# Three halves instead of two for the one-hot vectors of a recommendation model

### Which function is being tuned?

```python
e = jnp.stack([tbl_0[ids[:, 0]], ..., tbl_25[ids[:, 25]]], axis=1)
combined = jnp.concatenate([dense_features[:, None, :], e], axis=1)
interactions = jnp.einsum('bfd,bgd->bfg', combined, combined)
z = interactions[:, iu, ju]            # the pairs above the diagonal
h = jnp.concatenate([z, r_dense_features], axis=1)
h = jnp.maximum(h @ W_top1 + b_top1, 0.0)     # 479 -> 512
h = jnp.maximum(h @ W_top2 + b_top2, 0.0)     # 512 -> 256
y = h @ W_top3                                # 256 -> 1
```

### Which lines change?

The room for one-hot vectors grows from eight chunks, two halves, to twelve, three halves. A pick's halves take the three places in turn. The first half of pick `pn` now waits until pick `pn - 2` has ended; its second half waits until the first half of pick `pn - 1` has been used. The comparisons and matmuls are the same.

```diff
+OR = 3
...
-        onehot = sb("onehot", [P, VC, CW], F32R)
+        onehot = sb("onehot", [P, OR * HALF, CW], F32R)
...
+        def onehot_place(pn, c):
+
+            return (2 * pn + c // HALF) % OR * HALF + c % HALF
...
-                        mm = nc.tensor.matmul(ps_t[:, n % 2, 0:CW], tables[k][part][:, c * D:(c + 1) * D], onehot[0:VP, c, :],
+                        mm = nc.tensor.matmul(ps_t[:, n % 2, 0:CW], tables[k][part][:, c * D:(c + 1) * D], onehot[0:VP, onehot_place(pn, c), :],
                                               start=(c == 0 and part == 1), stop=(c == VC - 1 and part == 0))
...
-                    if c == 0 and pn:
+                    if c == 0 and pn >= 2:
+
+                        dve.wait_ge(tp_ready, place[picks[pn - 2]] + 1)
+                    elif c == HALF and pn:
+
                         dve.wait_ge(onehot_used, pn)
-                    elif c == HALF and pn:
-                        w = picks[pn - 1]
-                        dve.wait_ge(tp_ready, place[w] + 1)
-                    last = nc.vector.tensor_scalar(onehot[0:VP, c, :], ids_k,
+                    last = nc.vector.tensor_scalar(onehot[0:VP, onehot_place(pn, c), :], ids_k,
                                                    row_id[0:VP, c:c + 1], None, ALU.is_equal)
```

### Where does the old version spend its time?

How to read it: one execution, slowest core, us unless ns; L and a number is a source line. 1 busy time by engine, 2 the same in 40 slices (tenths; PEclk the granted TensorE clock), 3 DMA queues, 4 the chain that set the end, 5 groups by cost and what they waited for, 6 DMA issues and landing times.

```text
span 372.8 us, 13639 instructions
## 1 busy us (share of the span) xinstructions
PE 333.3 (89%) x5904; PEld 302.9 (81%) x5904; DVE 252.1 (68%) x735; ACT 144.2 (39%) x259; POOL 247.7 (66%) x266
## 2 busy tenths in 40 slices
PE   0567778998899999999999999999999999999996
PEld 0556567997798998899988998899889988899884
DVE  1899998788779458865779368845867276922320
ACT  2345443444343443433443334333443434333232
POOL 3777776677777777777777767777677777770100
PEclk9999999999899999999999999999999999999999
DMA  7999642454536235442626245532653264423500
GB/s 232 287 281 268 187 120 68 137 142 109 148 89 161 69 105 139 87 146 74 173 78 169 70 129 120 138 79 77 162 165 73 73 169 101 94 64 70 88 17 2
DMA packets 67797, 46.23 MB, mean 124 GB/s; under 512 B 52159, under 2 KB 59343, under 8 KB 67738
## 3 DMA queue, kind: packets, MB, share of 16 engines
q1 hardware_dynamic: 54156, 16.05, 19.9%
q0 software_dynamic: 8272, 16.85, 16.6%
q10 hardware_dynamic: 5310, 12.45, 10.2%
HBM read 39.58 MB, written 5.76 MB: 122 GB/s over the span
## 4 chain that ended last, share of the span: by engine, by line
PE 79%; DVE 10%; issue 5%; ACT 2%; DMA 2%; ACTq 1%; DVEq 0%
PE ps_t L416 39%; PE ps_m L476 12%; PE ps_g L455 12%; DVE onehot L644 8%; PE ps_m L489 7%; PE ps_t L430 7%; DMA ids_b<-in_ids_rows 2%; PE ps_g L450 2%; ACT xt L546 1%; PE ps_m L497 1%; ACTq L582 1%; DVE table_lo L652 1%; ACT w_hi L587 0%; ACT h L601 0%; ACT table_hi L530 0%
## 5 line engine op out<-in xcount | busy, mean ns | idle before, releaser
L391 POOL DMA_INDIRECT x<-in_tbl,idx x256 | 245.7, 960 | 87.4 <-issue 73.1
L644 DVE TENSOR_SCALAR onehot<-ids_b,row_id 125x256 fp32r<-125x256 int32 x608 | 191.6, 384 | 80.0 <-PE ps_t L416 72.6
L416 PE MATMUL ps_t<-onehot,table_lo 125*128 125x256 f32 x608 | 158.1, 298 | 28.6 <-DVE table_lo L652 13.2
L416 PE MATMUL ps_t<-onehot,table_hi 125*128 125x256 f32 x608 | 148.9, 282 | 0.0
L416 PEld LDWEIGHTS ps_t<-onehot,table_lo 125*128 125x128 f32 x608 | 115.6, 190 | 38.7 <-issue 19.9
L416 PEld LDWEIGHTS ps_t<-onehot,table_hi 125*128 125x128 f32 x608 | 116.1, 191 | 0.2
L546 ACT COPY xt<-ps_t 128x256 f32<-128x256 f32 x80 | 54.4, 679 | 135.0 <-PE ps_t L416 135.0
L455 PEld LDWEIGHTS ps_g<-xt 128*27 128x27 f32 x3584 | 41.0, 105 | 16.4 <-issue 14.7
L455 PE MATMUL ps_g<-xt 128*27 128x27 f32 x3584 | 50.2, 193 | 3.7 <-issue 2.3
L557 ACT COPY xt<-ps_t 128x512 f32<-128x512 f32 (+1 forms) x68 | 48.4, 711 | 1.1 <-PE ps_t L430 1.1
L430 PE MATMUL ps_t<-ident,x 128*128 128x128 f32 x256 | 39.8, 275 | 0.0
(11 more groups left out here) (50 smaller groups left out, 197.3 us busy)
## 6 DMA issues: line engine op xcount, KB each, us to landing
ids_b<-in_ids_rows ACTq DMA_DIRECT2D x16, 640.0 KB
arrived<-in_tbl SPq DMA_DIRECT2D x12, 448.0 KB
z_scratch<-zs SPq DMA_DIRECT2D x56, 87.8 KB
x<-in_tbl,idx POOLq DMA_INDIRECT x256
arrived<-z_scratch SPq DMA_DIRECT2D x32, 58.5 KB
dn<-in_dense_cols ACTq DMA_DIRECT2D x8, 128.0 KB, 2.3
arrived<-z_scratch SPq DMA_DIRECT2D x15, 52.0 KB
arrived<-in_w_pairs SPq DMA_DIRECT2D x1, 702.0 KB
```

What stands on the lines that cost most here:

```text
L391: pool.indirect_dma_start(x[:, n % XR, i, :], None, table, bass.IndirectOffsetOnAxis(ap=idx[:, v * TPP + tl, f:f + 1], axis=0))\
L416: mm = nc.tensor.matmul(ps_t[:, n % 2, 0:CW], tables[k][part][:, c * D:(c + 1) * D], onehot[0:VP, c, :], start=(c == 0 and part == 1), sto ...
L644: last = nc.vector.tensor_scalar(onehot[0:VP, c, :], ids_k, row_id[0:VP, c:c + 1], None, ALU.is_equal)
```

### How long did it take before?

| | |
|---|---|
| Median of 3 executions | 373.97 us (373.83 to 376.12) |
| The profiled execution's own time | 374.57 us |
| Its span | 372.8 us |
| TensorE matmuls, busy | 333.3 us, 89% of the span |
| VectorE, busy | 252.1 us, 68% |
| ScalarE, busy | 144.2 us, 39% |
| GpSimd, busy | 247.7 us, 66% |
| TensorE in the chain that ended last | 79% |
| VectorE in that chain | 10% |

### Did it help?

New time over old: 0.989, so faster.

The changed kernel takes 370.80 us (median of 6 executions, 369.36 to 372.45), the kernel before beside it 374.14 us (6 executions, 373.57 to 376.99). The ratio is 0.989, with a 95% interval of 0.985 to 0.993: between 0.7% and 1.5% faster. In the kernel after, the comparisons stand at L652, the picks at L423, ScalarE's copies of picks at L553.

The account below looks back on a forecast made before the run. VectorE was taken to bound 19 to 54 us and TensorE 97 to 338 us. Savings of 1.3 us from listed waits and 0.5 us from middle phases, 1.8 us off 373.97, gave 372.2 us, within 370.0 to 375.0.

Parts of the forecast that it names:

- listed waits for one-hot vectors: TensorE's waits between 55 and 345 us, 3.6 us on matmuls and 1.8 us on weight loads; 1.3 us counted saved.
- waits in the middle phases: One-hot vectors delayed by the split of the interactions in six phases; 1.6 us at most, 0.5 us counted saved.
- the longest wait: TensorE's 1.6 us wait, put down to splitting the first layer's weights, itself waiting for ScalarE; claimed to stay.
- From 19 to 54 us: VectorE is busy throughout this stretch without idle time, so the added room cannot start anything sooner.
- The strongest way to a slower kernel: Earlier comparisons hold VectorE when interaction blocks need evicting; TensorE waits about 0.3 us in seven phases, giving 376 us.

Follow-up runs that it names:

- old waits and earlier copy: Against the kernel before: three places with its old waits, ScalarE's rounding copy of the first layer's weights two picks earlier; 374.96 us, ratio 1.0021 (0.9991 to 1.0051).
- changed again: The changed kernel, unaltered, run again beside the kernel before on the chip of its parts; 371.49 us, ratio 0.9924 (0.9905 to 0.9943).
- changed and earlier copy: The changed kernel with ScalarE's rounding copy of the first layer's weights two picks earlier, against the kernel before; 370.47 us, ratio 0.9896 (0.9852 to 0.9941).
- two parts: Against the kernel before, new waits in the first two pairs of tiles only, 374.50 us, and in the six later pairs only, 372.25 us.

### Why was the prediction right in its outcome and wrong in both its terms?

The forecast was 372.2 us, 1.8 us below before, most likely within 1%. Measured were 370.8 us and a ratio of 0.989 (0.985 to 0.993). The direction holds, the time lies inside the range of 370.0 to 375.0 us, and the size is larger than was forecast: a little over 1%, though the interval reaches below 1%. The forecast added up two savings, 1.3 us of listed waits for one-hot vectors and 0.5 us of waits in the middle phases. The first came out too large and the second too small. That the errors had opposite signs, so that the time still fell into the range, is luck.

**The main cause.** The change pays ahead of the first-layer blocks, in the six later pairs of tiles. There VectorE splits the interactions (about 2 us of casts and subtractions) between two one-hot vectors, and with two halves it could not get ahead before the split. In the third of these phases it came back at 200.30 us and had the first half done at 201.62 us; TensorE began the pick 0.15 us later, after 0.52 us of idle time. With three halves VectorE is back at 198.83 us, and TensorE starts the pick at 200.41 us without idle time. Of the 1.36 us that this is sooner, 0.77 us were there at the pick before, and 0.6 us were gained in this phase. Not every phase gained so much: in the one before it the pick went from 160.52 to 158.57 us, but 1.84 of these 1.95 us were there at the pick before, and TensorE still idled 0.47 us. With the new waits in the six later pairs alone the kernel saved 2.0 us (0.9 to 3.0) of the 2.8 us (2.1 to 3.6) that the whole change saved on that chip. With three places and the old waits it saved 0.2 us (-0.7 to 1.1), so neither the larger buffer nor its addresses do it.

The traces give the same size. From the transposes near 99 us, behind the split of the first layer's weights, to the last product, by the timelines:

| Waits in the later pairs | us in each trace | mean |
|---|---|---|
| old (before; old waits; new in the first pairs only; old waits and earlier copy) | 270.40, 270.23, 270.91, 271.26 | 270.70 |
| new (in the later pairs only; changed; changed again; changed and earlier copy) | 269.41, 268.46, 268.49, 269.15 | 268.88 |

The difference of the means is 1.8 us. One of the old and two of the new include a part of a stretch near 98 us in which TensorE's granted clock was at its lower level, told below; counted from the pick after it, where no such stretch is left, it is 1.9 us. TensorE's idle time ahead of and within the six picks behind a split adds up to 1.98, 3.18, 2.69 and 2.15 us with the old waits and to 0.97, 1.00, 0.64 and 1.15 us with the new ones. The means, 2.50 and 0.94 us, put 1.6 us of the gain there.

**The term for the middle phases was too small.** The forecast saw this wait, priced it at six times 0.27 us, 1.6 us at most, and then counted 0.5 us. The runs show 1.6 to 2.0 us. Two errors made it small. The 0.27 us came from a single phase, while the six phases idled 0.26, 0.27, 0.52, 0.16, 0.45 and 0.32 us, 1.98 us in all; and nothing in the profile gave a reason to count only a third of the 1.6 us. All six bear the label "issue" in the profile of the kernel before, so they were not in the 3.6 + 1.8 us that the list of waits puts down to one-hot vectors. In the kernel with three places and the old waits one of them is labelled "issue" (0.50 us) and another, in the same place of another phase, as a wait for the comparisons (0.50 us).

The Trainium skill, page "Perfetto Trace Analysis", section "Optimization Strategy", says that a gap that repeats on the engine that should be saturated can mean that there isn't enough room for the next buffer. The traces agree in part: the gap stood in all six phases of the kernel before, 1.98 us in all, and came to 1.00 us in the changed one. But with the room alone, and VectorE's old waits, it stayed (3.18 us).

**The term for the listed waits was too large.** Between 55 and 345 us TensorE waited 5.4 us for one-hot vectors. The forecast took the longest wait, 1.6 us, as fixed and a third of the other 3.8 us as saved, 1.3 us. The waits near 60 us did go as it assumed: counted from the first pick, the picks there started 0.7 and 1.1 us sooner in the changed kernel's trace. But the new waits in the first two pairs alone saved 0.3 us (-0.7 to 1.2). The step that failed is the one that treated the longest wait, behind the split of the first layer's weights, as a fixed cost that "stays". It is the end of a chain from an earlier pick through ScalarE's eviction and copy to VectorE's subtraction, 7.8 us from pick to pick in every trace that has the copy in its old place. What is gained within the chain is paid back at its end: the pick within it started 0.9 us sooner, and the wait grew from 1.56 to 2.79 us. With ScalarE's copy moved two picks earlier and the new waits, TensorE's wait fell to 1.00 us and the chain's stretch to 6.0 us.

The chain doesn't take the lead with which it is entered. In the trace with new waits in the first two pairs alone, that lead was 1.9 us over the one with three places and old waits, at the chain's start and at its end. It fell by 1.2 us on the way to the next pick, where TensorE's granted clock was at its lower level, behind a wait of 2.72 us; with the copy moved earlier, behind a wait of 1.00 us, the clock stayed at its upper level. A stretch at the lower level cost 1.3 us there. The forecast had no term for it. How much of the early lead the lower clock takes in the median execution stays open, as no run changed the clock alone.

**What held.** From 19 to 54 us nothing changed, as VectorE has no idle time there. The strongest way to a slower kernel, dot-product blocks evicted late, did not come: of the 56 blocks only the last began behind an idle stretch, before (0.42 us) and after (0.32 us).

**What the single profiles blur.** Of the 2.2 us between the two spans, 0.5 us lie ahead of the first pick (13.19 against 12.68 us). With the old waits and three places it began at 12.23 us, so this start is scatter and not an effect of the change. The two parts saved 0.3 and 2.0 us and the whole change 2.8 us beside them and 4.0 us (1.1% of 374.14 us) in the first comparison; the intervals allow this difference to be scatter.

### What carries over to other kernels?

Where the busiest engine idles at the same place of every phase, count that gap in every phase, whatever label it bears, before pricing the buffer that would remove it. A place more helps where the producer has another duty of some length, as it lets the producer get ahead before it; it gives nothing where the producer is busy all the time. And before a gain is booked, follow the chain to the next long wait: time won between its ends is handed back there, unless the chain itself is shortened. Where a change makes one wait of the busiest engine longer, even if the sum of the waits falls, look at the granted clock behind it.

### What did the runs show that was not expected?

The blocks of 64 small dot products scatter with no reason that the profile shows. The block that started at 141.18 us in the kernel before was cut by an idle stretch on TensorE:

```profile
141.18 0.56 PE L455 MATMUL ps_g<-xt 128*27 128x27 f32 x42
141.91 0.72 PE L455 MATMUL ps_g<-xt 128*27 128x27 f32 x22 [0.17 <-issue]
```

and in the changed kernel ran through:

```profile
140.70 0.74 PE L462 MATMUL ps_g<-xt 128*27 128x27 f32 x64
```

Others went the other way. From one kernel to another such a block changed by up to some 0.7 us, which is as much as the effect sought in a phase, so single phases of two traces could not be compared; means over several kernels could. So the changed kernel's first trace, counted from the first pick 1.3 us ahead of the kernel before at 65 us, was only 0.1 us ahead at 79 us, with no wait of a pick between. The cause was not looked for.

At the end of the wait behind the split of the first layer's weights, where nothing else held TensorE, the gap from the last comparison to the matmul that it releases was 0.14 us before and after (96.82 to 96.95 us and 96.30 to 96.44 us). The Trainium skill, page "Perfetto Trace Analysis", section "Summary: the profiler window per engine type", says that the passing on of a semaphore lies outside the windows that the profiler shows for VectorE and TensorE; these 0.14 us agree with it.
